# Expert weights in a ring of twelve homes, asked for nine tiles ahead

## What was changed

The ring of weights has twelve homes, eight in the two `kt` tiles and four in the `vr` tiles. Two homes share a semaphore. The loads run nine tiles ahead instead of three, and the first nine are issued by ScalarE as soon as the table of tiles stands, before its pads and before its part of the seven early groups of the shared expert.

```diff
-AHEAD = 3
+AHEAD = 9
...
-        w_ex = [kt[i // 4][:, :, :].rearrange("p c t -> p (c t)")[:, (i % 4) * (2 * F + D):(i % 4 + 1) * (2 * F + D)] for i in range(RW)]
+        w_ex = [kt[i // 4][:, :, :].rearrange("p c t -> p (c t)")[:, (i % 4) * (2 * F + D):(i % 4 + 1) * (2 * F + D)] for i in range(2 * GRP)]
+        w_ex += [vr[i][:, :, :].rearrange("p h d -> p (h d)")[:, 0:2 * F + D] for i in range(RT - 2 * GRP)]
...
-                    slot = (k - 1) % RW
-
-                    pe.wait_ge(S[f"w_tile{slot}"], (r * 2 + (k - 1) // RW) * 16 + 16)
+                    slot = (t - 1) % RT
+
+                    pe.wait_ge(S[f"w_tiles{slot // 2}"], (t - 1) // RT * 32 + 32)
...
             act.wait_ge(S["tab_done"], 3)
             act.wait_ge(S["pad_set"], 4)
+            def weights_in(t, k):
+
+                after(act, "dn_done", t, 1 - RT)
+                e = act.value_load(tab[0:1, 0, bass.ds(t, 1)], min_val=0, max_val=NE - 1)
+                act.dma_start(w_ex[k][:, :], w_ffn[bass.ds(e + 1, 1), :, :].rearrange("a p c -> p (a c)")).then_inc(S[f"w_tiles{k // 2}"], 16)
+
+            act.wait_ge(S["tab_done"], 3)
+            for k in range(AHEAD):
+                weights_in(k, k)
+
             for g in range(1, NEARLY + 1):
 
                 for e in range(NE // 2 + 2 * g - 2, min(NE, NE // 2 + 2 * g)):
                     pad_out(act, e)
                 early(g, g % 2)
-
-            def weights_in(t, k):
-
-                after(act, "dn_done", t, 1 - RW)
-                e = act.value_load(tab[0:1, 0, bass.ds(t, 1)], min_val=0, max_val=NE - 1)
-                act.dma_start(w_ex[k][:, :], w_ffn[bass.ds(e + 1, 1), :, :].rearrange("a p c -> p (a c)")).then_inc(S[f"w_tile{k}"], 16)
-
-            act.wait_ge(S["tab_done"], 3)
-            for k in range(AHEAD):
-                weights_in(k, k)
...
                 if ok(t + AHEAD, NTILE):
-                    weights_in(t + AHEAD, (k + AHEAD) % RW)
+                    weights_in(t + AHEAD, (t + AHEAD) % RT)
```

More of the change, by code:

```diff
@@ L244, in build @@
             S[f"y_tile{i}"] = sem(f"y_tile{i}")
-        for i in range(RW):
-            S[f"w_tile{i}"] = sem(f"w_tile{i}")
+        for i in range(RT // 2):
+            S[f"w_tiles{i}"] = sem(f"w_tiles{i}")
         for i in range(YR):
@@ L803, in tile @@
                         m = nc.tensor.matmul(bank[4 + i][:, j * D:(j + 1) * D], hide[i][:, j * 128:(j + 1) * 128],
-                                             w_ex[(k - 2) % RW][:, 2 * F:], start=True, stop=True)
+                                             w_ex[(t - 2) % RT][:, 2 * F:], start=True, stop=True)
                     m.then_inc(S["dn_done"], 1)
```

## The computation

```python
h = concat([patch_tokens(x), txt], axis=1)          # [64, 113, 128]
h = h + attention(layernorm(h))                     # 8 heads of 64
xf = layernorm(h).reshape(-1, 128)
shared = swiglu(xf @ shared_gate_up.T) @ shared_down.T
affinity = sigmoid(xf @ gate_w.T)                   # [7232, 16]
_, sel = top_k(affinity + expert_bias, 3)
gating = affinity[sel] / sum(affinity[sel])
expert_out = swiglu(xf @ expert_gate_up[e].T) @ expert_down[e].T
out = h + shared + sum_k(gating_k * expert_out[sel_k])
```

## Baseline

| what | before |
|---|---|
| median of three runs | 893.45 us |
| lowest and highest | 886.98 and 895.52 us |
| the profiled execution | 894.25 us, span 892.5 us |
| PE, DVE, ACT, POOL busy in the span | 75%, 69%, 50%, 62% |
| POOL scatters to `expert_rows` (L552) | 195.5 us busy in 200 instructions, 75.2 us idle before them |
| loads of weights (`kt<-in_w_ffn`) | 100, 192.0 KB each, 2.8 us from issue to landing |
| idle of PE before the gate and up matmuls (L794), all 400 together | 0.0 us |

### One profiled run, no edit

One profiled execution on the slowest core, in us unless ns is written; L12 is line 12 of the kernel. 1 busy time (PEld: TensorE's weight loads), 2 busy tenths in 40 slices (PEclk: granted clock), 3 DMA queues, 4 the chain that ended last, 5 costly groups with the idle time before them and its releaser, 6 DMA issues.

```text
span 892.5 us, 20076 instructions
## 1 busy us (share of the span) xinstructions
PE 666.0 (75%) x6114; PEld 543.3 (61%) x6114; DVE 619.6 (69%) x2098; ACT 446.8 (50%) x1058; POOL 551.3 (62%) x695
## 2 busy tenths in 40 slices
PE   3846999888888888888989876897777877776000
PEld 2624787767777777777877763586655655565000
DVE  1685889988899898998899874475455455554163
ACT  1644887767777776777777651243332333222000
POOL 3353134676766767667566567377777777777564
PEclk9976999999999999999899776899999999999555
DMA  9810000000100100001010012576666666662396
GB/s 282 242 27 20 2 2 16 30 27 27 31 25 30 33 27 27 28 27 36 19 33 30 27 36 84 185 226 198 182 174 187 177 195 174 177 175 77 93 357 215
DMA packets 66543, 88.39 MB, mean 99 GB/s; under 512 B 14119, under 2 KB 59056, under 8 KB 66283
## 3 DMA queue, kind: packets, MB, share of 16 engines
q1 hardware_dynamic: 30212, 35.74, 14.4%
q10 hardware_dynamic: 23680, 28.06, 10.7%
q0 software_dynamic: 12544, 23.31, 7.7%
HBM read 56.46 MB, written 33.01 MB: 100 GB/s over the span
## 4 chain that ended last, share of the span: by engine, by line
DVE 25%; issue 21%; POOL 16%; PE 16%; DMA 10%; ACT 1%; POOLq 1%; DVEq 0%; SPq 0%
POOL expert_rows L552 9%; DMA expert_rows<-yb,dst_i 6%; DVE mx L1169 5%; POOL dispatched L539 4%; DMA x2t<-expert_rows 3%; PE bank L612 2%; DVE v L1215 2%; PE bank L712 2%; PE bank L744 2%; PE bank L696 1%; DVE vr L1210 1%; PE bank L794 1%; DVE s L1174 1%; DVE pay L1221 1%; DVE xn L1164 1%
## 5 line engine op out<-in xcount | busy, mean ns | idle before, releaser
L552 POOL DMA_INDIRECT expert_rows<-yb,dst_i x200 | 195.5, 978 | 75.2 <-issue 53.2
L539 POOL DMA_INDIRECT dispatched<-pay,sloti x192 | 196.1, 1021 | 56.3 <-issue 52.4
L1291 DVE TENSOR_TENSOR yb<-bank,gd 128x256 f32<-128x256 f32 x100 | 42.3, 423 | 100.1 <-DMA expert_rows<-yb,dst_i 95.5
L794 PE MATMUL bank<-xe,kt 128*128 128x256 f32 x400 | 106.3, 389 | 0.0
L803 PE MATMUL bank<-kt,hide 128*128 128x128 f32 x400 | 68.8, 295 | 49.8 <-DVE hide L1281 49.2
L949 ACT ACTIVATE xe<-bank 128x256 f32<-128x256 f32 x100 | 38.3, 383 | 135.0 <-PE bank L782 133.0
L803 PEld LDWEIGHTS bank<-kt,hide 128*128 128x128 f32 x400 | 56.4, 194 | 76.9 <-DVE hide L1281 74.8
L612 PE MATMUL bank<-xt,wqkv 128*128 128x452 f32 x384 | 100.9, 394 | 1.3 <-DVE xt L1188 0.7
L509 POOL TENSOR_SCALAR ve<-mv 113x1 f32<-113x1 f32 x64 | 15.5, 243 | 122.8 <-DVE mv L1194 122.5
L724 PEld LDWEIGHTS bank<-vf,pt 113*128 113x128 bf16 x512 | 48.2, 99 | 56.8 <-issue 56.8
L724 PE MATMUL bank<-vf,pt 113*128 113x65 bf16 x512 | 55.5, 197 | 32.7 <-DVE h L1181 31.8
(11 more groups left out here) (166 smaller groups left out, 1730.4 us busy)
## 6 DMA issues: line engine op xcount, KB each, us to landing
kt<-in_w_ffn ACTq DMA_DIRECT2D x100, 192.0 KB, 2.8
xs_all<-dispatched SPq DMA_DIRECT2D x100, 140.0 KB, 2.5
x2t<-expert_rows SPq DMA_DIRECT2D x16, 672.0 KB
out_h<-h ACTq DMA_DIRECT2D x16, 224.0 KB
x2t<-in_x ACTq DMA_DIRECT2D x4, 864.0 KB, 7.2
x2t<-in_x SPq DMA_DIRECT2D x4, 864.0 KB, 7.3
expert_rows<-yb,dst_i POOLq DMA_INDIRECT x200
dispatched<-pay,sloti POOLq DMA_INDIRECT x192, 2.4
```

The costliest lines, as they stand in the source:

```text
L539: pool.indirect_dma_start(out=xs_dram[:, :], out_offset=bass.IndirectOffsetOnAxis(ap=sloti[:, q % (PAYS // GRP), b % GRP, c:c + 1], axis=0 ...
L552: pool.indirect_dma_start(out=y_dram[:, :], out_offset=bass.IndirectOffsetOnAxis(ap=dst_i[:, slot, j:j + 1], axis=0), in_=yb[slot % RW][:, ...
L794: m = nc.tensor.matmul(bank[3 - i][:, j * TR:(j + 1) * TR], w_ex[slot][:, j * F:(j + 1) * F], xe[1 - i][:, :], start=True, stop=True)
```

## Forecast, written ahead of the run

GpSimd's 256 us of scatters were taken to set the pace, so only their start moves: nine loads delay ScalarE 7.6 us, TensorE's idle 3.35 us leaves 4.3 us, 893.45 + 4.3 = 897.7 us. Predicted 897.5 us, range 891 to 904 us.

## Measured

The edit cost 0.89% of the run time.

The kernel with the change takes 899.79 us (median of 12 runs, 894.8 to 904.04), the kernel before 892.13 us (12 runs, 886.98 to 895.52). The ratio is 1.0089, with a 95% interval of 1.0061 to 1.0117: slower by 0.9%, 7.7 us by the medians. Single executions of one kernel spread over 9 us, so the size is known to within 5.4 to 10.4 us. The profiled executions have spans of 897.4 and 892.5 us. They differ by less than the medians, because in the one of after the table of tiles happened to stand 2.1 us earlier.

The account below looks back on a forecast made before the run.

Parts of the forecast that it names:

- No gain from the deeper ring: Expert tiles: 0.0 us TensorE idle before gate and up matmuls, GpSimd's 200 scatters take 256 us, so no wait is removed.
- Where it hurts: Start of the tiles: nine loads on ScalarE delay the early groups, and TensorE starts tile 0 at 577.1 instead of 572.86 us.
- the issue of a load: ScalarE's queue ahead of pads and early groups: three loads took 2.53 us, 0.84 us each, so nine take 7.6 us.
- ScalarE paced the early groups already: Seven early groups of the shared expert: all slip by 7.6 us, TensorE's last matmul of them from 569.5 to 577.1 us.
- the idle time of 3.35 us: TensorE before tile 0: this idle time absorbs part of the 7.6 us slip, leaving tile 0 4.3 us later.
- the slowdown stays within 1%: Whole kernel: time within 1% of before, chance 0.75; slower by over 1% 0.21, faster by over 1% 0.04.
- The strongest way to a slower kernel: ScalarE's nine loads and eight pads at 1.13 us each: TensorE free near 582.7 us, kernel 903.4 us; over 1% slower: 0.21.
- The late rows of tile 0: Before tile 0: last pads, issued near 570 us, hold its load back by about the same as TensorE's 4.3 us.

## Looking back

### Why the prediction was right, and which term was too small

**The main cause.** The nine early loads block ScalarE. It works in order, and they take 12.07 us before its first pad and its first Silu of the seven early groups of the shared expert; TensorE waits for that Silu's product (11.1 us of idle time), gets to tile 0 9.5 us later, and GpSimd's first scatter comes 7.66 us later (34.39 us after ScalarE's first issue behind the table, before 26.73). GpSimd's block of 200 scatters sets the pace from there on and is as long as before, so the end moves by the same: 899.79 against 892.13 us, ratio 1.0089. With the ring and the lead of nine kept and only the first loads put back behind the early groups, the kernel took 892.55 us (0.9986, 0.9954 to 1.0018). With nine loads of 4 KB put in that place in the old kernel it took 898.7 us (1.0078, 1.0042 to 1.0114), and TensorE came to tile 0 8.5 us later. So it is the issuing, with the reading of a number for each load, and not the ring and not mainly the bytes.

**No gain from the deeper ring: right.** The prediction said that no load of weights was waited for, since the profile before has 0.0 us of idle time before the gate and up matmuls, and that GpSimd's 256 us of scatters bound the tiles. The block measured 256.1 us before and 255.6 us after, and the run with the first loads put back shows no difference by the ring and the lead alone.

**Where it hurts: right.** The prediction had the loads hold up the early groups, TensorE reach tile 0 late, and the 3.35 us of idle time there take part of it. That is the path that the chain of waits shows after the change.

**The size: too small, above all by one term.** It forecast 4.3 us and 897.5 us; the loss was 7.7 us, and the time lay inside the range of 891 to 904 us. The term that was mis-sized is the issue of a load, put at 2.53 us over three, 0.84 us. A row of three that lasts 2.53 us goes from the first start to the last end, and holds only two full periods: (2.53 - 0.35) / 2 = 1.09 us, with 0.35 us for one issue alone. Nine such periods are 9.8 us and not 7.6. Measured were 12.07 us for nine, 1.34 each, and 1.11 each with 4 KB loads. The 2.06 us between the two lie in the reading of the expert's number from the table: the nine reads behind the loads take 4.63 us with full loads and 2.56 us with thin ones. In the stretch from 551.5 to 562.5 us of the kernel after, the transfer engines were 0.86 busy at 261 GB/s.

**Three smaller terms that the sum did not have.** ScalarE's first Silu comes 12.0 us later, and these steps lead from there to the first scatter:

| step | us |
|---|---|
| ScalarE's first Silu of the early groups | +12.0 |
| slack of TensorE before it needs the product | -0.8 |
| low granted clock behind the 11.1 us of idle time | +1.8 |
| TensorE's idle time before tile 0, gone (3.35), and 0.17 of overlap in the records | -3.5 |
| tile 0 faster, 5.63 instead of 7.45 us | -1.8 |
| GpSimd's first scatter | +7.7 |

The prediction said that ScalarE paced the early groups already, so that they slip by as much as its loads take. The trace before shows otherwise: TensorE was busy for 15.00 of the 15.00 us from 551 to 566 us, so it was TensorE that paced them. The matmuls that need the first Silu's product started 3.63 us after ScalarE's first issue in the old kernel and 14.82 us after it in the new kernel, 11.2 us later and not 12.0, so 0.8 us of the hold-up cost nothing. The other two terms are of the clock and happen to cancel. Behind 11.1 us of idle time TensorE was granted 0.52, and the first group took 1.8 us longer (4.21 against 2.39 us). In tile 0 it was granted 1.00, coming from work, where before it had come from 3.35 us of idle time and was granted 0.60, which gave 1.8 us back. Of the terms behind the first Silu only the idle time of 3.35 us was forecast.

**Where it was lucky.** The sum started from a median of 893.45 us, and twelve runs of the kernel before give 892.13 us, so the forecast time is 2.3 us off while the forecast change is 3.4 us off. That the slowdown stays within 1% is not certain: the interval of 0.6 to 1.2% holds both sides. The strongest way to a slower kernel was that ScalarE's loads and pads all cost 1.13 us a piece, with TensorE free only near 582.7 us. TensorE was free at 28.93 us after ScalarE's first issue, which is 582.5 us on the clock of the trace before, but for another reason: the loads cost 1.34 us a piece, and two pads 1.4 us, less than the 1.51 us of before. The 903.4 us of that way (903.3 us by its own numbers) were not reached because tile 0 was faster and the start 1.3 us lower.

**The late rows of tile 0 were not on the path.** The prediction had the last pads hold back the load of tile 0 as much as TensorE. It was asked for at 23.49 us instead of 16.78 us, but TensorE was busy with the early groups until 28.9 us, and did not wait for it. Moving the nine loads to SyncE turns this round: TensorE is free early, waits 5.90 us for the rows, and the kernel took 894.39 us (1.0041, 1.0003 to 1.0079).

**Three loads cost nothing that is seen.** With only three loads in the early place the kernel took 891.34 us (0.9994, 0.9963 to 1.0026), though the first Silu came 4.1 us later. TensorE started tile 0 1.6 us later, since the idle time before it took the rest, and the faster tile 0 (5.63 us instead of 7.45) gave that back.

**The issue beside the transfer.** The Trainium skill, page "DMA: Bandwidth & Descriptors", section "Issuing engines are not separate DMA queues", says that the time in which a sequencer initiates a DMA is "usually small relative to the DMA itself". For such loads in a row the trace does not bear this out: 1.34 us from one to the next, with the reading of the number, beside 2.8 us from issue to landing, and on an engine that has other work behind them it is this time that counts. The section also says that DMAs of all engines run on the same transfer engines; no run here tests that.

**What stays open.** Why a read of the number from the table takes 0.64 to 0.80 us instead of 0.28 us beside full loads was not taken apart, nor whether nine loads spread between the Silus would be free, nor how the cost grows between three loads and nine.

### What to carry to other kernels

A DMA issued from an engine that also computes is an instruction in that engine's order: a prefetch of nine loads with a number read for each stood 12 us in front of its next activation here. Before moving issues forward, find what the same engine has behind them and how much slack that work has. Three loads fitted here and nine did not; the 3.35 us of idle time in front of tile 0 were the larger part of that slack. And take the price of an issue from start to start, not from the length of a group divided by its count.

### What the runs showed of the hardware that was not expected

- A load from ScalarE's queue whose address is read from a table keeps the queue for 1.09 us when three follow each other, 1.11 us with 4 KB and 1.34 us with 192 KB in a row of nine, though the issue alone lasts 0.35 us. The reading of the number is 0.28 us of it and the arithmetic of the address 0.15 us. A 48th of the bytes saves only 17%, and that part lies in the reads, five of nine of which last 0.64 to 0.80 us beside full loads.
- Idle time of TensorE costs more than itself, and its absence gives something back. Behind 11.1 us of idle time the granted clock was 0.52 and the first early group took 1.8 us longer. When the early groups ended too late for TensorE to idle before tile 0, tile 0 ran at full granted clock and its chain took 5.63 us instead of 7.45 us; the run with three early loads shows the same 5.63 us.
